# A graph network kernel: the last edge stage's gather adds onto the edge features in the tile

### What does this kernel compute?

```python
h = jnp.maximum(_layernorm(x, axis=-1), 0.0)                 # (12500, 64) f32: table3
m = jax.nn.relu(feats[src] + edge_h) + EPS                   # feats = h, edge_h = edge_attr_64 (400000, 64)
gmax = jax.ops.segment_max(m, dst, num_segments=N)
ex = jnp.exp(m - gmax[dst])
den = jax.ops.segment_sum(ex, dst, num_segments=N)
a = ex / den[dst]
h = jax.ops.segment_sum(m * a, dst, num_segments=N)
```

### What was edited?

The gather of the last edge stage writes into the tile that holds the edge features, with the DMA's add, and without the operand for the bounds check. The tile of the gathered rows is gone. GpSimd waits for the edge features of the block to be in the tile, TensorE waits for the gathers alone and turns each group of 128 edges with one transpose.

```diff
+        def gather_onto(rows, table, idx, s):
+            for j in range(T):
+                for half in range(2):
+                    nc.gpsimd.indirect_dma_start(rows[:, j, half, :], None, table,
+                                                 IND(ap=idx[:, half * T + j:half * T + j + 1], axis=0), compute_op=ALU.add
+                                                 ).then_inc(s, 16)
...
-                g = [sb(f"e3_g{i}", [P, T * P], F32, ctx) for i in range(2)]
...
-                        top = pool.to_reg(N - 1)
-
                         def g_block(it, par):
                             pool.wait_ge(idx_in[par], 32 * (it + 1))
-                            wait_reuse(pool, z_ready[Q - 1][par], it)
+                            pool.wait_ge(eh_in[par], 64 * (it + 1))
                             pool.sem_inc(begun, 1)
-                            gather(g[par], table3, idx[par], gathered[par], top)
+                            gather_onto(eh[par], table3, idx[par], gathered[par])
...
                         def turn_in(it, par):
-                            pe.wait_ge(eh_in[par], 64 * (it + 1))
                             pe.wait_ge(gathered[par], GOT * (it + 1))
...
-                                    nc.tensor.matmul(in_order(zT[q])[:, jj, :], g[par][:, j * P:(j + 1) * P], ident[:],
-                                                     start=True, stop=False)
-                                    mm = nc.tensor.matmul(in_order(zT[q])[:, jj, :], eh[par][:, j, :, :].rearrange("p h f -> p (h f)"),
-                                                          ident[:], start=False, stop=True)
+                                    mm = nc.tensor.transpose(in_order(zT[q])[:, jj, :],
+                                                             eh[par][:, j, :, :].rearrange("p h f -> p (h f)"), ident[:])
```

### What did one profiled run look like?

The page is one execution under the profiler, slowest core; times in us unless marked ns, Lnnn a source line. Parts: engine busy times, 40 slices in busy tenths (PEclk is TensorE's granted clock), DMA queues, the critical chain, the costliest instruction groups (busy, mean ns, idle before and its releaser), DMA issues. The chain is left out here.

```text
span 17753.4 us, 144687 instructions
## 1 busy us (share of the span) xinstructions
PE 6537.9 (37%) x36852; PEld 5679.9 (32%) x36852; DVE 6800.4 (38%) x7637; ACT 2370.1 (13%) x4095; POOL 13163.8 (74%) x13058
## 2 busy tenths in 40 slices
PE   4666665554333333333311111111113333333333
PEld 4555555554222222222211111111103333333333
DVE  5555555553322223333321111111125555555555
ACT  1111111111111111111000000000002222222222
POOL 6777777776777777777777777777777777777775
PEclk7666666676566666666655555555556666666665
DMA  3333333332344444344322222222224444444442
GB/s 94 92 92 92 90 92 92 91 93 59 78 100 100 100 100 100 100 100 101 81 54 63 63 63 63 64 63 63 63 52 130 137 137 137 137 137 137 137 136 74
DMA packets 2549418, 1664.84 MB, mean 94 GB/s; under 512 B 1757693, under 2 KB 2059576, under 8 KB 2549254
## 3 DMA queue, kind: packets, MB, share of 16 engines
q1 hardware_dynamic: 1666054, 616.14, 13.9%
q0 software_dynamic: 428608, 431.63, 11.4%
q10 hardware_dynamic: 454720, 616.68, 9.8%
HBM read 919.12 MB, written 743.42 MB: 94 GB/s over the span
## 5 line engine op out<-in xcount | busy, mean ns | idle before, releaser
L307 POOL DMA_INDIRECT e_g<-table,e_idx x9408 | 9375.4, 997 | 3083.3 <-issue 3010.5
L307 POOL DMA_INDIRECT e_g<-table,e_sd x3136 | 3128.7, 998 | 1099.8 <-issue 1009.3
L833 PE MATMUL e_zT<-ident,e_g 128*128 128x128 f32 x3136 | 874.3, 374 | 2841.0 <-DMA e_g<-table,e_idx 2841.0
L329 DVE TENSOR_TENSOR_SCAN e_R<-e_same,e_R,e_gT 128x512 f32<-128x512 bf16 x392 | 502.0, 1281 | 3631.5 <-PE e_gT L744 3611.0
L537 DVE TENSOR_TENSOR e_hot_low<-e_numbers,e_low 128x1024 bf16<-128x1024 f32 x784 | 956.4, 1220 | 1980.3 <-PE e_cnt L443 1962.5
L744 PE MATMUL e_gT<-ident,e_g 128*128 128x128 f32 x1568 | 385.9, 428 | 3433.0 <-DMA e_g<-table,e_idx 3433.0
L833 PEld LDWEIGHTS e_zT<-ident,e_g 128*128 128x128 f32 x3136 | 710.7, 279 | 2878.3 <-DMA e_g<-table,e_idx 2619.5
L688 DVE TENSOR_TENSOR_SCAN e_R<-e_reset,e_R,e_zW 128x512 f32<-128x512 bf16 x392 | 501.8, 1280 | 2859.4 <-PE e_zW L645 2831.7
L462 PE MATMUL e_zT<-e_eaT,e_wpad 80*128 80x128 f32 x6272 | 1429.1, 372 | 0.0
L744 PEld LDWEIGHTS e_gT<-ident,e_g 128*128 128x128 f32 x1568 | 307.6, 224 | 3503.8 <-DMA e_g<-table,e_idx 3503.8
L967 ACT COPY e_o<-e_oT 128x512 f32<-128x512 f32 x784 | 458.0, 586 | 7104.7 <-PE e_oT L958 7084.0
(11 more groups left out here) (232 smaller groups left out, 10586.0 us busy)
## 6 DMA issues: line engine op xcount, KB each, us to landing
stream<-e_o ACTq DMA_DIRECT2D x1176, 256.0 KB, 3.7
e_same<-same_d SPq DMA_DIRECT2D x1568, 128.0 KB, 3.1
stream<-e_o ACTq DMA_DIRECT2D x392, 512.0 KB
e_g<-table,e_idx POOLq DMA_INDIRECT x9408
own_at_start<-e_zero SPq DMA_DIRECT2D x196, 512.0 KB
e_own<-own_at_start SPq DMA_DIRECT2D x784, 128.0 KB
e_eh<-in_edge_attr SPq DMA_DIRECT2D x784, 128.0 KB
maxes<-e_max ACTq DMA_DIRECT2D x196, 512.0 KB
```

The source lines that it names most:

```text
L307: nc.gpsimd.indirect_dma_start(g[:, j * P + half * F:j * P + (half + 1) * F], None, table, IND(ap=idx[:, half * T + j:half * T + j + 1], a ...
L833: nc.tensor.matmul(in_order(zT[q])[:, jj, :], g[par][:, j * P:(j + 1) * P], ident[:], start=True, stop=False)
```

### What were the times without the change?

| what | us |
|---|---|
| median of 3 runs | 17752.64 (17749.36 to 17759.48) |
| the profiled execution, and its span | 17755.15, 17753.4 |
| busy over the whole span: GpSimd / VectorE / TensorE / ScalarE | 13163.8 / 6800.4 / 6537.9 / 2370.1 |
| busy from 14,000 to 17,200 us (inside the last edge stage): GpSimd / VectorE / TensorE / ScalarE | 2409.72 / 1876.43 / 1163.63 / 813.20 |
| DMA engines in the same 3,200 us | busy share 0.48, 137 GB/s |

### Faster or slower?

Run time went up by 9.3%.

| what | before | after |
|---|---|---|
| median | 17753.99 us (4 runs) | 19396.62 us (4 runs, 19396.33 to 19401.22) |
| ratio to before | | 1.0926, 95% interval 1.0907 to 1.0945 |
| span of the profiled execution | 17753.4 us | 19394.9 us |

The account below looks back on a forecast made before the run. GpSimd's 3136 back-to-back gathers were taken to bound the last edge stage, at about 4150 us. A net +50 ns each gave +157 us, to about 17,900 us, with about 2 us from the shorter turn; range 17,480 to 18,600.

Parts of the forecast that it names:

- GpSimd's gathers set the length of the last edge stage: Last edge stage: GpSimd issues 3136 gathers back to back at about 1.32 us each, 4150 us in all.
- TensorE's saved matmuls would bring next to nothing: Last edge stage: removing half of the matmuls into zT takes nothing off the path, except about 2 us at its end.
- the new wait for the edge features: Last edge stage: edge features must be in the tile before its gather starts; this wait should stay hidden.
- The room it gave for the load to land: Last edge stage: 9.5 us left between the edge features' load being issued and the next-but-one block's first gather.
- the price of one gather times 3136: Last edge stage: what counts is one gather instruction's price; 10 ns each are 31 us over 3136 gathers.
- the term for the price of one gather in its new form: Last edge stage's gathers, adding and unchecked: likeliest a net +50 ns each, +157 us in all.
- the upper size of a penalty: Last edge stage's gathers: at most 262 ns more each, the node-stage gathers' gap, which would be +820 us.
- The prediction's downward case: Last edge stage: add free, missing check saves 80 ns a gather, 250 us less, to 17,500 us; chance of faster 0.37.
- A second term, the rest of the change: End of the last edge stage: only the last block's shorter turn on TensorE counts, about 2 us earlier.
- more to describe for each row: Last edge stage's gathers: adding needs the destination read as well, so each row takes more describing; no separate size given.
- leaving out the bounds check can only shorten the instruction: Last edge stage's gathers: dropping the check cannot lengthen the instruction; 80 ns saved was assumed in the faster case.

### Why was the prediction wrong?

**What held.** The prediction said that GpSimd's gathers set the length of the last edge stage, so that TensorE's saved matmuls would bring next to nothing. The trace agrees: TensorE's busy time in the stage fell from 1503 to 963 us, and the stage grew from 4148 to 5792 us. It also said that the new wait for the edge features would stay hidden. Inside the stage it did: GpSimd's idle time at such a wait is 0.3 us, the same gap as ahead of every gather. The room it gave for the load to land before the change, 9.5 us, ended one gather too early, at the last gather of a block instead of the first of the next; it was 10.8 us, and after the change 23.3. And it said that what counts is the price of one gather times 3136. The sum closes: busy time +1709.2 us, idle time -62.8 us, against 1642.6 measured.

**The step that failed** is the term for the price of one gather in its new form, with the add and without the bounds check. The prediction put the net change at +50 ns a gather (+157 us), and took 262 ns as the upper size of a penalty, from the distance between the node stages' 125-row gathers (1259 ns) and the edge stages' 128-row ones (997 ns). Neither form has an add in it. The measured net is +545 ns (997 to 1542), eleven times the term and twice its bound, so the time came out at 19,397 us, not 17,900, and above the range's end of 18,600. A gap between two other forms was no bound for a form that no row showed. The prediction's downward case, a free add and 80 ns saved by the missing check, did not occur either: the add costs 598 ns, and the check alone is worth 53.

A second term, the rest of the change, was put at about 2 us, and it is larger. Without the add, the change's shared tile and single transpose took the kernel from 17607.3 us (only the check left out) to 17568.5 us. Of these 39 us, 34 are idle time of GpSimd ahead of the gathers. This helped the change, so it isn't why the time came out too high.

**The main cause is the add, and it is paid in GpSimd's instruction.** With all of the change in place but the add (the edge features are then left out of the sum), the gather took 944 ns and the kernel 17568.5 us; with the add it takes 1542 ns and 19396.6 us. That is 598 ns a gather and 1828 us in the time. The extra isn't made of bytes: with rows of half the length the instruction still took 1542 ns and the kernel 19393.1 us. Most of it isn't made of rows either: with 64 rows instead of 128 the add still cost 511 ns (1413 against 902). By an estimate, a straight line through those two sizes, the prediction's reason, more to describe for each row, accounts for about 174 of the 598 ns; the other 424 come with each instruction, whichever of the two sizes it has.

The Trainium skill bears on this in two places. The Trainium skill's page "DMA: Bandwidth & Descriptors", section "SWDGE vs HWDGE vs iDMA", says that for a DMA issued from GpSimd the engine's own cores compute the descriptors, and that accumulating while moving is only to be had there. The trace agrees in that the price of the add appears as busy time of GpSimd. The Trainium skill's page "Collectives: The Full Stack", section "The bandwidth ceiling: the fold count and why AG ≠ RS ≠ AR", says that the reducing step of a collective carries two read descriptors for each chunk, as there are two sources. No run here shows descriptors, nor that this gather is built like that step; what the runs show is a row's price going from 0.66 to 2.0 ns (by the same line, an estimate), and the software queue's packets: 428,608 before and 779,840 after, (779,840 - 428,608) / 3136 = 112 more for each adding gather.

**The check.** The prediction said that leaving out the bounds check can only shorten the instruction, and it did. Left out alone, it took a gather from 997 to 944 ns and the kernel to 17607.3 us (ratio 0.9918, 0.9901 to 0.9934). Beside the add it is worth only 8 ns: with the check put back the adding gather took 1550 ns and the kernel 19423.2 us. So the change hides a gain of 146 us, and the 39 us of its other parts, under the add's loss of 1828 us.

**What stays open:** what GpSimd does in the some 424 ns that the add costs in each instruction independently of its rows. No run looks inside the instruction, and only two sizes were run.

### What carries over to other kernels?

Where GpSimd issues indirect DMAs back to back and sets the pace, ask what each option of that DMA costs an instruction on that engine: here an add costs 598 ns, a bounds check 53 on a plain gather. TensorE's second matmul was done in time in which TensorE would have waited; moving that sum into the gather put 1828 us on the engine that sets the pace, and gave back 39 us at most. Try such an option on its own (here the check alone, which gains 0.8%), since a bundle shows only the sum.

### What did the runs show that was not expected?

- The length of a plain gather hardly depends on its rows: 944 ns for 128, 902 for 64. Fewer and larger gathers might pay where they are possible; none was tried here.
- The adding gather's packets follow its rows. A plain gather has 32 packets in the software queue (77,344 for 2419 gathers inside the stage before), with 64 rows as with 128, as the kernel's count stayed at 428,608. An adding one of 128 rows has 144 (374,456 for 2601 after). With the add and 64 rows the kernel's count was 579,136, (579,136 - 428,608) / 3136 = 48 more for each gather, so 80. The queue's share of the 16 engines went from 11.4% to 15.6% of a longer span.
- Plain gathers of 128 rows stall at a fixed count, adding ones don't. In the last edge stage before, GpSimd stands idle for 2.1 to 3.3 us after every 112 gathers, which are seven blocks (27 times), with nothing in the profile that it waits for; the timelines of GpSimd from 14,000 to 14,400 us show three such gathers:

```profile
14053.13 1.00 POOL L307 DMA_INDIRECT e_g<-table,e_idx  x1 [2.76 <-issue]
...
14200.87 1.00 POOL L307 DMA_INDIRECT e_g<-table,e_idx  x1 [2.29 <-issue]
14349.03 1.00 POOL L307 DMA_INDIRECT e_g<-table,e_idx  x1 [2.72 <-issue]
```

With only the check left out, the stalls stand at the same gathers and last 2.9 to 4.3 us. With all of the change but the add they last 1.9 to 2.1 us, which is where that kernel's 34 us less idle time comes from; the line gives GpSimd's idle time in total, the times and the longest, from 14,000 to 17,200 us:

```profile
POOL e_eh L315 <- issue: 796.4, 2483, 2.1
```

The longest such gap is 0.3, the ordinary one, in the change and also in the run with 64 rows and no add (17405.1 us), from 14,000 to 17,000 us:

```profile
POOL e_eh L315 <- issue: 736.3, 2416, 0.3
```

These stalls are the idle time that the change gives back: 27 of them come to 74 us before, 66 beyond the ordinary gaps, and 4 of these go to the longer wait ahead of the stage's first gather. They are absent with adding gathers, one every 1.85 us, and with half the rows at a faster pace. What sets them, and why they are shorter with the shared tile and the single transpose, no run shows.
